# A pair's diagonal maxima split between VectorE and GpSimd, and the context rounded ahead of the query

### Which function is being tuned?

```python
x = x + L0_xattn(ctx, ctx, layernorm(x), ...)       # one head of width 128
x = x + L0_ffn(layernorm(x), ...)                   # experts, two of eight
x = x + L1_xattn(layernorm(x), ctx, ...)            # 16 heads of width 64
x = x + L1_ffn(x, ...)

scores = einsum('bhqd,bhkd->bhqk', q * SCALE, k)    # k = ctx @ Wk
attn   = softmax(scores)                            # over the 6,404 keys
out    = einsum('bhqk,bhkd->bqhd', attn, v)
```

### What was edited?

In `prepare`, GpSimd waits for the two loads of the context themselves and no longer for VectorE's rounded copy of it; VectorE makes that copy ahead of the parts of the query, not behind them. In `many_heads`, VectorE makes the two products of the first half of the queries, and GpSimd makes the two of the second half, after its addition of group 97 of a pair, with a semaphore of its own.

```diff
 # prepare, GpSimd
-            pool.wait_ge(ctx_ready, 1)
+            pool.wait_ge(ctx_in[0], 16)
             for c in range(KCH):
                 at, width = c * BANK, chunk_width(c)
+                if at + width > half:
+                    pool.wait_ge(ctx_in[1], 16)
 # prepare, VectorE
-            dve.wait_ge(q_ready, 1)
-            dve.tensor_copy(g.q_hi[:, :], q[:, :]).then_inc(q_hi_ready, 1)
-            dve.wait_ge(q_hi_ready, 1)
-            dve.tensor_tensor(g.q_lo[:, :], q[:, :], g.q_hi[:, :].bitcast(F32), ALU.subtract)
             dve.wait_ge(ctx_in[0], 16)
             dve.tensor_copy(g.ctx_r[:, 0:half], g.ctxT[:, 0:half])
             dve.wait_ge(ctx_in[1], 16)
             dve.tensor_copy(g.ctx_tail[:, :], g.ctxT[:, TILES * P:NK])
             dve.tensor_copy(g.ctx_r[:, half:NK], g.ctxT[:, half:NK]).then_inc(ctx_ready, 1)
+            dve.wait_ge(q_ready, 1)
+            dve.tensor_copy(g.q_hi[:, :], q[:, :]).then_inc(q_hi_ready, 1)
+            dve.wait_ge(q_hi_ready, 1)
+            dve.tensor_tensor(g.q_lo[:, :], q[:, :], g.q_hi[:, :].bitcast(F32), ALU.subtract)
 # many_heads, GpSimd, behind the addition of group n
+                    if n == 2 * 4 * CHUNKS + 1 and p + 1 < PAIRS:
+                        pool.wait_ge(max_found, p + 1)
+                        for head in range(2):
+                            last = shift_diagonal(pool, g, 1, head)
+                        last.then_inc(minus_pool, 1)
 # many_heads, TensorE, scores of a pair's first tile
-                        pe.wait_ge(minus_ready, 2 * p - 1 + h)
+                        pe.wait_ge((minus_ready, minus_pool)[h], p)
 # many_heads, VectorE, shift_by
-                for h in range(HALVES):
-                    for head in range(2):
-                        last = shift_diagonal(dve, g, h, head)
-                    last.then_inc(minus_ready, 1)
+                for head in range(2):
+                    last = shift_diagonal(dve, g, 0, head)
+                last.then_inc(minus_ready, 1)
```

More of the change, by code:

```diff
@@ L1229, in many_heads @@
         s_banks, o_banks, aux = banks[:, 0:4, :], banks[:, 4:6, :], banks[:, 6:8, :]
-        names = ("aux_full", "aux_act", "aux_dve", "keys_rounded", "q_rounded", "rise_ready", "minus_ready", "s_ready", "p_ready",
+        names = ("aux_full", "aux_act", "aux_dve", "keys_rounded", "q_rounded", "rise_ready", "minus_ready", "minus_pool", "s_ready", "p_ready",
                  "pv_done", "den_vector", "den_pool", "max_found", "inverted", "o_copied")
-        (aux_full, aux_act, aux_dve, keys_rounded, q_rounded, rise_ready, minus_ready, s_ready, p_ready,
+        (aux_full, aux_act, aux_dve, keys_rounded, q_rounded, rise_ready, minus_ready, minus_pool, s_ready, p_ready,
          pv_done, den_vector, den_pool, max_found, inverted, o_copied) = (core.sem(n) for n in names)
```

### Where does the old version spend its time?

One profiled execution on the slowest core, in us unless ns is written; L12 is line 12 of the kernel. 1 busy time (PEld: TensorE's weight loads), 2 busy tenths in 40 slices (PEclk: granted clock), 3 DMA queues, 4 the chain that ended last, 5 costly groups with the idle time before them and its releaser, 6 DMA issues. The chain is left out here.

```text
span 2393.5 us, 37986 instructions
## 1 busy us (share of the span) xinstructions
PE 2296.4 (96%) x12683; PEld 1231.0 (51%) x12683; DVE 1771.7 (74%) x3226; ACT 1582.6 (66%) x2243; POOL 1024.8 (43%) x901
## 2 busy tenths in 40 slices
PE   6899798989999999999999999999999999999996
PEld 3788695544444444444444444444444444444445
DVE  6788415768887888788888887888788788876663
ACT  5676336867776777677767776776777677765551
POOL 5100120015454545444554454455445445457880
PEclk9999899989999999999999999999999999999997
DMA  2000215420000000000000000000000000000002
GB/s 71 1 1 1 65 36 191 181 102 18 14 12 19 23 14 17 14 27 14 12 19 23 14 17 14 23 19 12 14 28 14 16 23 14 17 14 28 18 8 88
DMA packets 81757, 75.07 MB, mean 31 GB/s; under 512 B 4856, under 2 KB 65048, under 8 KB 81184
## 3 DMA queue, kind: packets, MB, share of 16 engines
q1 hardware_dynamic: 81568, 72.67, 9.2%
HBM read 41.71 MB, written 30.95 MB: 30 GB/s over the span
## 5 line engine op out<-in xcount | busy, mean ns | idle before, releaser
L1277 POOL TENSOR_TENSOR den<-den,p_ring 128x416 f32<-128x416 f32 (+1 forms) x800 | 948.0, 1188 | 826.3 <-ACT p_ring L1438 826.3
L1438 ACT ACTIVATE p_ring<-banks_d 128x1024 f32<-128x1024 f32 (+1 forms) x816 | 827.7, 1023 | 145.4 <-PE banks_d L1298 114.4
L1546 DVE TENSOR_TENSOR den<-den,p_ring 128x608 f32<-128x608 f32 (+1 forms) x800 | 823.7, 1040 | 39.5 <-ACT p_ring L1438 35.1
L1312 PE MATMUL banks_d<-p_ring,v 128*64 128x512 f32 (+1 forms) x3264 | 827.1, 610 | 0.0
L1522 DVE CUSTOM_DVE_ANT_0 rise<-banks_d,rise 128x512 f32<-128x512 f32 x672 | 462.1, 688 | 244.5 <-PE banks_d L1335 240.9
L1448 ACT ACTIVATE rise<-banks_d 128x512 f32<-128x512 f32 x672 | 401.0, 597 | 232.1 <-PE banks_d L1335 231.5
L1298 PE MATMUL banks_d<-q,kk 64*128 64x512 f32 x3264 | 533.3, 402 | 0.0
L1298 PEld LDWEIGHTS banks_d<-q,kk 64*128 64x128 f32 x3264 | 300.1, 186 | 99.5 <-ACT p_ring L1438 29.2
L1312 PEld LDWEIGHTS banks_d<-p_ring,v 128*64 128x64 f32 (+1 forms) x3264 | 182.8, 135 | 320.5 <-issue 239.2
L1298 PE MATMUL banks_d<-q,kl 64*128 64x512 f32 x1632 | 327.3, 391 | 0.0
L1335 PE MATMUL banks_d<-ahead,q 64*128 64x512 f32 x1344 | 306.3, 445 | 6.4 <-DVE q L1535 3.0
(11 more groups left out here) (257 smaller groups left out, 2223.5 us busy)
## 6 DMA issues: line engine op xcount, KB each, us to landing
v_scratch<-v_stage SPq DMA_DIRECT2D x100, 256.0 KB, 2.0
v<-v_scratch SPq DMA_DIRECT2D x96, 256.0 KB
o_scratch<-o_raw SPq DMA_DIRECT2D x8, 512.0 KB, 4.0
o_all<-o_scratch SPq DMA_DIRECT2D x8, 512.0 KB, 7.4
up<-in_c_fc SPq DMA_DIRECT2D x8, 256.0 KB, 2.7
down<-in_c_proj SPq DMA_DIRECT2D x8, 256.0 KB, 3.1
ctxT<-in_ctxT SPq DMA_DIRECT2D x1, 1602.0 KB, 11.4
ctxT<-in_ctxT SPq DMA_DIRECT2D x1, 1600.0 KB, 7.9
```

Of the source, the lines that this page charges most:

```text
L1277: pool.tensor_tensor(acc, acc, new, ALU.add).then_inc(den_pool, 1)
L1312: last = pe.matmul(o_banks[rows, h, :], v[0:keys, ci % VRING, t % 4, rows], p_ring[0:keys, G % RING, head * BANK:(head + 1) * BANK], start ...
L1438: act.activation(p_ring[0:keys, G % RING, :].rearrange("p (b n) -> p b n", b=2), s_banks[0:keys, 2 * h:2 * h + 2, :], ACT.Exp, scale=scale ...
L1546: dve.tensor_tensor(acc, acc, new, ALU.add).then_inc(den_vector, 1)
```

### What were the times without the change?

| | |
|---|---|
| median of 3 executions | 2394.97 us (2390.13 to 2395.66) |
| the profiled execution's own time / its span | 2395.56 us / 2393.5 us |
| PE busy | 2296.4 us, 96% |
| VectorE (DVE) busy | 1771.7 us, 74% |
| ScalarE (ACT) busy | 1582.6 us, 66% |
| GpSimd (POOL) busy | 1024.8 us, 43% |
| POOL additions to `den`, 128x416, x800 | mean 1188 ns |
| mean granted TensorE clock | 0.981 of full speed |

### What did the forecast say?

TensorE was taken to stand still behind other engines, at changes of pair and in `prepare`. 2394.97 - 7.6 (seven changes of pair) - 5 (`prepare`) gave about 2382 us; predicted 2382.5 us, range 2375 to 2390.

### Did it help?

The kernel needs nearly the same time, 0.49% less.

| | before | after |
|---|---|---|
| median of 3 executions | 2394.97 us | 2382.68 us (2379.61 to 2384.16) |
| ratio, 95% interval | | 0.9951 (0.9937 to 0.9966) |
| profiled execution: time / span | 2395.56 / 2393.5 us | 2379.61 / 2377.9 us |
| PE, DVE, ACT busy | 2296.4, 1771.7, 1582.6 us | 2295.7, 1772.6, 1583.1 us |
| POOL busy | 1024.8 us | 1053.9 us |

The kernel is faster by 12.3 us in the medians, 0.5%. The profiled execution after is the fastest of its three, so its trace shows 15.6 us less span. By the starts of the same products in both traces, 7.5 us of them are gained up to the first product of the one-head attention (70.54 and 63.08 us), 5.2 us between the first and the last first-half product with `minus`, and 1.3 and 1.7 us in the stages between and behind, which the change doesn't touch. Busy times barely move, but for GpSimd, which got 14 products: what went is waiting.

A forecast was written before the change was run, and what follows sets the result against it.

The forecast's parts named there:

- The total: Whole kernel: 2394.97 - 7.6 - 5, about 2382 us; 2382.5 us predicted, faster by over 0.3% at 0.78.
- The wait at a change of pair: Change of pair: TensorE idles 1.09 us for `kl`; moving two of four products takes some 2 us off its chain, ending the idling.
- Its sum: Seven changes of pair: about 1.1 us of TensorE's idle time saved at each, 7.6 us in all.
- GpSimd's new work: Change of pair: GpSimd's two 512-column products take about 1.5 us each, 3 us in all, finished near 742.
- The danger named: Change of pair: GpSimd's products take twice the estimate, the four-buffer ring fills, each change costs 1 us more; about 2397 us.
- The start in `prepare`: `prepare`: TensorE starts the maxima near 22.8 us, not 29.54; up to 6.7 us gained, query parts 1 to 2 late, 5 counted.
- The gain was kept: `prepare`, after the start: the maxima run at VectorE's rate, so the 5 us counted are not lost later.
- the picture that both engines stretch: `prepare`: VectorE's two roundings (1.82 us each) beside GpSimd slow both engines; the query's parts may come 1 to 2 us late.

### Why was the prediction right, and which step of it missed?

The main cause is that two waits of TensorE were cut, because VectorE reaches sooner what TensorE waits for. In `prepare` the rounded context comes ahead of the query's parts, and the first product of the maxima starts at 22.40 us and not at 29.54. At a change of pair two of four products no longer stand ahead of the next keys' low parts, and each of the seven changes takes 1.2 us less. The kernel went from 2394.97 to 2382.68 us. With the part in `prepare` alone it was faster by 5.5 us (ratio 0.9977, with 2.9 to 8.1 us in its interval), with the divided products alone by 3.1 us (0.9987, 0.2 to 6.0 us).

**The total, and luck in it.** 2382.5 us were forecast and 2382.68 measured. The two parts measured alone add up to 8.6 us; the whole change, in three executions, gave 11.7 us by its ratio, with 8.1 to 15.1 in its interval. The profile after shows 3.0 us gained in stages that the change doesn't touch. So the mechanism was right, but a total that agrees to 0.2 us is in part luck: the terms agree less well.

**The wait at a change of pair.** The prediction said that TensorE's 1.09 us there come from `kl`, the low parts of the next pair's first keys, standing behind four products with the maxima in VectorE's order, and go when two of the four leave. The trace agrees: the stretch of TensorE from the group of key products ahead of the change to the next pair's first product with `minus` took 5.75 us before and 4.59 after. A pair without a fall of the clock went from 231.76 to 230.57 us. Keeping all four products on VectorE, but two of them behind `kl`, took 230.91 us: 0.85 of the 1.19 us are the order and only 0.34 are GpSimd's help.

**Its sum, the step that missed.** "About 1.1 us for each of seven changes of pair, 7.6 us" is right as the wait taken away (7 x 1.19 = 8.3) and too large as time, because it put the clock at nothing. Four profiles have an early `kl`: the whole change, the divided products alone, these with GpSimd's two made twice, and the four products on VectorE with two behind `kl`. In each of them TensorE's granted clock fell to 1.2 GHz shortly behind 5 of the 7 changes. In the four with the late `kl`, the kernel before and three in which only `prepare` was changed, it fell behind 2, 2, 3 and 4. A fall costs 1.53 us; two of the 31 lasted twice as long and cost about 3 us. That is 2.25 more falls, 3.4 us given back, and about 5 us left. Three kernels that changed only the work at the changes of pair were faster by 3.1, 6.2 and 4.3 us: the divided products, the same with GpSimd's made twice, and the changed order on VectorE.

The falls show in the times too. A 5 us stretch with a fall has 0.66 of the clock, so it lacks 1.7 us; 2.25 of them lack 3.8 us, which is 0.0016 of the kernel. The mean granted clock of the 30 timed executions of these three kernels was 0.9796 and that of 38 of the kernel before 0.9812; compared with the kernel before on the same chip the three were lower by 0.0023, 0.0012 and 0.0008, the last of which is within the noise. What makes the clock fall there was not isolated. It is not GpSimd's products, as it fell as often where all four stayed on VectorE. Nor is it longer idle time of TensorE: between the first and the last first-half product with `minus` of the kernel after none is longer than 0.50 us, against 1.32 before.

**GpSimd's new work.** About 1.5 us a product was forecast; 14 products took 1482 to 1547 ns each. The danger named, that it fills the ring of four buffers and each change of pair costs more, didn't come. With its two products made twice, 6 us at each change, the kernel had 0.9974 of the time of the kernel before, and with them made once 0.9987. ScalarE's exponential was then 1.06 us late, and TensorE's next key product on time.

**The start in `prepare`.** The prediction had TensorE start near 22.8 us, put 1 to 2 us against that for VectorE pieces stretched by GpSimd, and counted 5 us. The profiled execution started at 22.40, of which 0.39 us are due to an input that landed earlier; another kernel with the same `prepare` started at 23.76. So the query's parts were not late in one and about 1 us late in the other. The gain was kept, as forecast: from the first product of the maxima to the products for the last keys (29.54 to 59.77 us before, 22.40 to 52.90 after) TensorE took 30.2 and 30.5 us, at VectorE's rate. The one-head attention began at 63.08 and 64.44 us with the new `prepare` and at 69.23 to 71.55 in four kernels with the old one, 6.5 us apart in the mean; the 5 counted and the 5.5 timed are near.

What was off is the picture that both engines stretch: in the rows one waits for the other. VectorE's second rounding began 0.15 us ahead of a subtraction of GpSimd and kept its 1.82 us, while the subtraction of 1.26 us took 2.79. Where a subtraction of GpSimd had begun 0.6 or 0.9 us ahead, VectorE's first rounding took 2.32 or 2.88 us. The Trainium skill, "SBUF — State Buffer", section "Who interferes with whom", says that the pair of ports which the two share goes to the one that issues first, for its whole instruction, and the other blocks. These traces agree: the subtraction began with 1.67 us of the rounding to go, and 1.67 + 1.26 is 2.93 against the 2.79 measured.

**Which part of the start.** With only VectorE's order changed TensorE started at 23.60 us, with only GpSimd's early start at 27.49. The order is what counts. The early start adds at most the 1.2 us from 23.60 to 22.40, and the second kernel with both, at 23.76, shows nothing of it, so its worth is not shown.

### What carries over to other kernels?

An in-order engine that feeds the bottleneck should do first what is waited for first: here a new order on VectorE alone gave 5.9 of 7.1 us at the start of the maxima and 0.85 of 1.19 us at a change of pair, before any work went to another engine. The two reorderings were not run together. GpSimd, 43% busy, took 3 us more at each change of pair beside the critical path, and 6 us as well; doubling the work that is moved is a cheap way to see how much an engine has to spare. Time taken from a wait is not yet time taken from the kernel: compare the granted clock of the stretch behind it, in several profiles, ahead of counting it.

### What did the runs show that was not expected?

- The clock's falls. TensorE's granted clock dropped to 1.2 GHz behind 20 of 28 changes of pair in four profiles with the shorter wait and behind 11 of 28 in four with the longer, at 1.53 us for most. The kernel after had five falls with no idle time of TensorE above 0.50 us in that stretch of the kernel. What causes them stays open. The two levels are those that the Trainium skill names in "TensorE: Matmul & The Clock Gate", section "Part 1: The HAM clock gate (the "warmup" mystery)"; in the tables of the clock behind each change of pair the rows of 1.00 are the upper one and those of 0.66 mixtures of the two.
- One `prepare`, two starts. With the same instructions there TensorE began the maxima at 22.40 us in one execution and at 23.76 in another, with `x` ready 0.3 us later and GpSimd's first step 0.2 us earlier in the second, so that VectorE and GpSimd met in another order.
- A full ring without a price. With GpSimd's products made twice, ScalarE's exponential was 1.06 us late at the first change of pair and TensorE's next key product was not.
